# First self-attention of a two-layer decoder: the rotated copies of queries and keys made by transfers between partitions instead of by projections with swapped weights

## The edit

Each projection is made once. VectorE multiplies the same block by the cosines for the feature itself and by the sines for the neighbour; the sine parts are made first. SyncE then carries the sine parts of odd partitions to even ones and of even to odd, two transfers per tile into `turned`, and GpSimd adds the cosine part and what was carried. To leave a turn between the products and the adds, the projections run five tiles ahead instead of four (`LEAD`), with one more turn at the start, and `terms` is a ring of three. The signs of the sine table are turned about, and the two swapped weights are no longer loaded.

```diff
-    names = ["wq", "wk", "wv", "wo"] + (["wqs", "wks"] if rope else [])
+    names = ["wq", "wk", "wv", "wo"]
...
-            terms = m.sb("terms", [P, 2, 4, P])
+            terms = m.sb("terms", [P, 3, 2, 2, P])
+            turned = m.sb("turned", [P, 2, 2, P])
...
-        first, last = -5, NT + 3
+        LEAD = 5 if rope else 4
+        first, last = -LEAD - 1, NT + 3
...
         (SyncE, behind the loads)
+            for k in range(NT if rope else 0):
+                sync.wait_ge(rope_terms, 4 * (k + 1))
+                if has(k - 2):
+                    sync.wait_ge(q_ready, k - 1)
+                    sync.wait_ge(k_ready, k - 1)
+                for odd in range(2):
+                    sync.dma_start(turned[1 - odd:P:2, k % 2, :, :], terms[odd:P:2, k % 3, 1, :, :]).then_inc(rope_turned[k % 2], 16)
...
         (TensorE)
-                k = t + 4
+                k = t + LEAD
                 if has(k):
                     if has(k - 1):
                         if rope:
-                            pe.wait_ge(k_terms, 2 * k)
+                            pe.wait_ge(rope_terms, 4 * k)
...
-                    for i, n in enumerate(["wq", "wqs", "wk", "wks"] if rope else ["wq", "wk"]):
+                    for i, n in enumerate(["wq", "wk"]):
...
         (VectorE)
-                k, v = t + 4, u % 2
+                k, v = t + LEAD, (t + LEAD) % 3
                 if rope and has(k):
                     dve.wait_ge(qk_done, k + 1)
-                    if has(k - 2):
-                        dve.wait_ge(k_ready, k - 1)
-                        dve.wait_ge(q_ready, k - 1)
-                    for i in range(4):
-                        dve.scalar_tensor_tensor(
-                            terms[:, v, i, :].rearrange("p (b s) -> p b s", b=PER),
-                            p_qk[:, i * P:(i + 1) * P].rearrange("p (b s) -> p b s", b=PER), cols[:, i:i + 1],
-                            row_bc(table[:, i, :], PER), ALU.add, ALU.mult).then_inc(q_terms if i < 2 else k_terms, 1)
+                    if has(k - 3):
+                        dve.wait_ge(k_ready, k - 2)
+                        dve.wait_ge(q_ready, k - 2)
+                        dve.wait_ge(rope_turned[(k - 3) % 2], 32 * ((k - 3) // 2 + 1))
+                    for part in (1, 0):
+                        for i in range(2):
+                            dve.scalar_tensor_tensor(
+                                terms[:, v, part, i, :].rearrange("p (b s) -> p b s", b=PER),
+                                p_qk[:, i * P:(i + 1) * P].rearrange("p (b s) -> p b s", b=PER), cols[:, i:i + 1],
+                                row_bc(table[:, 2 * i + part, :], PER), ALU.add, ALU.mult).then_inc(rope_terms, 1)
...
         (GpSimd, tile t + 3 as before)
-                    pool.wait_ge(q_terms, 2 * (k + 1))
+                    pool.wait_ge(rope_turned[k % 2], 32 * (k // 2 + 1))
+                    pool.wait_ge(rope_terms, 4 * (k + 1))
...
-                    pool.tensor_tensor(qT[:, v, :], terms[:, v % 2, 0, :], terms[:, v % 2, 1, :], ALU.add).then_inc(q_ready, 1)
-                    pool.wait_ge(k_terms, 2 * (k + 1))
+                    pool.tensor_tensor(qT[:, v, :], terms[:, k % 3, 0, 0, :], turned[:, k % 2, 0, :], ALU.add).then_inc(q_ready, 1)
...
-                    pool.tensor_tensor(kT[:, v, :], terms[:, v % 2, 2, :], terms[:, v % 2, 3, :], ALU.add).then_inc(k_ready, 1)
+                    pool.tensor_tensor(kT[:, v, :], terms[:, k % 3, 0, 1, :], turned[:, k % 2, 1, :], ALU.add).then_inc(k_ready, 1)
...
-    c["c_rope8"] = np.concatenate([cos * scale, sin * scale, cos, sin], 1)
+    c["c_rope8"] = np.concatenate([cos * scale, -sin * scale, cos, -sin], 1)
```

More of the change, by code:

```diff
@@ L314, in attention @@
             table = m.sb("table", [P, 4, S])
-            cols = m.sb("cols", [P, 5])
+            cols = m.sb("cols", [P, 3])
             bo = m.sb("bo", [P, D])
@@ L334, in attention @@
         qk_done, v_done, v_copied = m.sem("qk_done"), m.sem("v_done"), m.sem("v_copied")
-        q_terms, k_terms, q_ready, k_ready, kblk_ready = (m.sem(n) for n in ("q_terms", "k_terms", "q_ready", "k_ready", "kblk_ready"))
+        rope_terms, q_ready, k_ready, kblk_ready = (m.sem(n) for n in ("rope_terms", "q_ready", "k_ready", "kblk_ready"))
+        rope_turned = m.sems("rope_turned", 2)
         s_done, maxed, exped, centred, c_exped = (m.sem(n) for n in ("s_done", "maxed", "exped", "centred", "c_exped"))
@@ L458, in _ @@
             if rope:
-                dve.tensor_copy(bvb[:, :], cols[:, 4:5].to_broadcast([P, P])).then_inc(bv_spread, 1)
+                dve.tensor_copy(bvb[:, :], cols[:, 2:3].to_broadcast([P, P])).then_inc(bv_spread, 1)
                 dve.wait_ge(bv_done, 1)
@@ L2043 @@
     arrays["w_gbl"] = np.stack([a["L1_xattn_gamma_l"], a["L1_xattn_beta_l"]], 1)
-    swap = np.arange(D) ^ 1
     for n in ("wq", "wk", "wv", "wo"):
@@ L2047 @@
         arrays["w1_" + n] = a["L1_attn_W" + n[1]].T
-    arrays["w0_wqs"], arrays["w0_wks"] = a["L0_attn_wq"][:, swap], a["L0_attn_wk"][:, swap]
     bq, bk = a["L0_attn_bq"], a["L0_attn_bk"]
-    arrays["w0_cols"] = np.stack([bq, bq[swap], bk, bk[swap], a["L0_attn_bv"]], 1)
+    arrays["w0_cols"] = np.stack([bq, bk, a["L0_attn_bv"]], 1)
     arrays["w0_bo"] = a["L0_attn_bo"]
```

## What the kernel has to compute

```python
q = (x @ wq + bq).reshape(B, S, 16, 8)      # k and v alike
def rope(x):                                 # the same for q and k
    even, odd = x[..., ::2], x[..., 1::2]
    return interleave(even * cos - odd * sin, even * sin + odd * cos)
scores = rope(q) . rope(k) / sqrt(8)  + causal mask
out = softmax(scores) @ v @ wo + bo          # x = x + out, then a norm
```

## Where the time went without the edit

| what | value |
|---|---|
| median of 3 runs | 2146.18 us (2146.11 to 2148.45) |
| profiled execution | 2146.88 us |
| its span, from first to last instruction | 2144.9 us |
| TensorE busy | 1922.7 us, 90% of the span |
| VectorE busy | 1484.4 us, 69% |
| ScalarE busy | 1440.5 us, 67% |
| GpSimd busy | 1140.4 us, 53% |
| mean granted clock of TensorE | 0.961 |

### Profiler output for the unedited kernel

The page is one execution under the profiler, slowest core; times in us unless marked ns, Lnnn a source line. Parts: engine busy times, 40 slices in busy tenths (PEclk is TensorE's granted clock), DMA queues, the critical chain, the costliest instruction groups (busy, mean ns, idle before and its releaser), DMA issues. The chain is left out here.

```text
span 2144.9 us, 62704 instructions
## 1 busy us (share of the span) xinstructions
PE 1922.7 (90%) x23592; PEld 1500.7 (70%) x23686; DVE 1484.4 (69%) x3923; ACT 1440.5 (67%) x4147; POOL 1140.4 (53%) x1477
## 2 busy tenths in 40 slices
PE   5899888399999999799969999966999999999898
PEld 2577565266666667466647888755888888888787
DVE  7699748566665556477746766657777777777567
ACT  4588645387777888488857888837666666666532
POOL 5566449378777878645532333208544544445420
PEclk9999969699999999899989999988999999999999
DMA  3000000200000000000011111110000000000101
GB/s 88 10 3 2 4 6 2 73 23 1 1 1 1 1 1 1 11 2 2 2 32 31 33 35 32 31 68 3 3 17 5 15 17 5 15 15 3 54 8 37
DMA packets 38729, 37.27 MB, mean 17 GB/s; under 512 B 7566, under 2 KB 32158, under 8 KB 38174
## 3 DMA queue, kind: packets, MB, share of 16 engines
q1 hardware_dynamic: 29214, 29.06, 4.7%
q10 hardware_dynamic: 9216, 4.20, 0.7%
HBM read 20.66 MB, written 4.19 MB: 12 GB/s over the span
## 5 line engine op out<-in xcount | busy, mean ns | idle before, releaser
L1023 POOL TENSOR_TENSOR ff_hl<-ff_hid,ff_hh 128x512 fp32r<-128x512 f32 x272 | 353.1, 1306 | 113.2 <-ACT ff_hh L1262 106.7
L1883 POOL TENSOR_TENSOR sm_zsum<-sm_zsum,sm_logits 128x512 f32<-128x512 f32 x120 | 154.7, 1289 | 276.1 <-ACT sm_logits L1909 274.4
L1191 DVE TENSOR_TENSOR ff_hid<-ff_p_b,ff_hid 128x512 f32<-128x512 f32 x240 | 164.2, 685 | 157.4 <-ACT ff_hid L1251 157.1
L1926 ACT ACTIVATE sm_sT<-sm_p_s 128x512 f32<-128x512 f32 x128 | 69.5, 595 | 221.9 <-PE sm_p_s L1719 221.9
L1251 ACT ACTIVATE ff_hid<-ff_p_h,ff_b 128x512 f32<-128x512 f32 x272 | 185.7, 683 | 48.0 <-PE ff_p_h L1079 46.7
L581 ACT ACTIVATE at_pr<-at_p_s,at_small 128x64 f32<-128x64 f32 x512 | 154.9, 329 | 62.4 <-DVE at_small L469 62.4
L1262 ACT ACTIVATE ff_hh<-ff_hid 128x512 fp32r<-128x512 f32 x272 | 170.1, 625 | 38.4 <-DVE ff_hid L1191 36.2
L1895 POOL TENSOR_TENSOR sm_logits<-sm_logits,sm_peak 128x512 f32<-128x512 f32 x128 | 163.1, 1296 | 12.5 <-ACT sm_comb L1944 11.9
L1733 PE MATMUL sm_p_l<-g_phi,g_xnT 128*128 128x256 f32 x512 | 142.2, 404 | 26.8 <-ACT sm_logits L1954 25.4
L548 POOL TENSOR_TENSOR at_kblk<-at_kT,at_heads 128x512 f32<-128x512 f32 x128 | 131.8, 1050 | 35.7 <-PE at_p_s L448 24.0
L1077 PE MATMUL ff_p_h<-ff_xh,ff_w1h 128*128 128x512 f32 x272 | 135.5, 498 | 11.3 <-ACT ff_hid L1251 7.5
(11 more groups left out here) (314 smaller groups left out, 5724.7 us busy)
## 6 DMA issues: line engine op xcount, KB each, us to landing
xa_kturn<-xa_ksin SPq DMA_DIRECT2D x128, 64.0 KB, 2.0
sm_w<-in_w_soft SPq DMA_DIRECT2D x8, 512.0 KB, 3.4
ff_whole<-in_L_ffn_rW SPq DMA_DIRECT2D x30, 128.0 KB, 2.5
early_xs<-in_x ACTq DMA_DIRECT2D x32, 64.0 KB, 1.9
ld_ctx<-in_ctx ACTq DMA_DIRECT2D x32, 64.0 KB, 2.0
x_kept<-early_xs SPq DMA_DIRECT2D x1, 2048.0 KB, 7.4
g_xnT<-x_kept SPq DMA_DIRECT2D x1, 2048.0 KB, 9.5
out_x<-sm_acc SPq DMA_DIRECT2D x8, 256.0 KB, 2.4
```

The source lines that it names most:

```text
L1023: eng.tensor_tensor(hl[:, q, :], hid[:, q, :], hh[:, q, :].bitcast(F32), ALU.subtract).then_inc(h_split, 1)
L1191: dve.tensor_tensor(h, p_b[e % 2][:, :], h, ALU.mult).then_inc(scaled, 1)
L1883: pool.tensor_tensor(z, z, logits[:, j % RING_L, :, :], ALU.add).then_inc(summed, 1)
```

## Measured

The edit hardly moved the run time (-0.25%).

The changed kernel takes 2141.65 us (median of 20 runs, 2138.43 to 2149.44), the kernel before 2148.27 beside it (20 runs, 2144.84 to 2151.25). The ratio is 0.9975, with a 95% interval from 0.9968 to 0.9982, or 5.4 us less (3.9 to 6.9). The forecast was 2140.9, 5.35 less than its starting point. The total agrees, but the sum behind it doesn't: one term, the opening, failed by 2.3 us, and about as much came from stages that the edit doesn't touch.

The account below looks back on a forecast made before the run. TensorE's own order was taken to hold middle turns at 5.83 us by a small margin, two loops of 5.66 just under it. Gains of 4.1 + 0.2 + 0.95 + 0.1 = 5.35 took 2146.18 to 2140.9, range 2138.5 to 2145.2.

Parts of the forecast that it names:

- the opening: First self-attention from its start to the fifth score maximum: 1.25 us earlier was forecast.
- The bound and the turn: Middle turns of the first self-attention: TensorE's order holds 5.83 us; two projections fewer bring 5.66.
- both loops named for 5.66: Scores, maximum, sums, reciprocal, scaled output, scores again; and VectorE's own order with the norm's GpSimd hop: 5.66 us each.
- The rival that TensorE was the whole bound: Middle turns: each of 25 gains 0.43 us, turns near 5.4, 2134 in all; chance 0.05.
- VectorE allows it: Middle turns: VectorE's products fit under the GpSimd hop and the added fourth wait costs nothing on the path.
- the 0.08: Room in us by which VectorE's products fit under the GpSimd hop of the norm in a turn.
- Turns: 25 middle turns of the first self-attention, 0.165 us less each: 4.1 us.
- Loads: Start of the stage: ten constants to load instead of twelve, 0.95 us gained, bounds 0.6 and 0.95.
- The transfers: Two per tile, issue 0.59 us each, landing 2.0, hidden with 2.4 us of cover before GpSimd's adds: cost 0.
- One more opening turn: Before the first scores: four turns of 2.43 us instead of three of 3.29, taken as 0.1 gained.
- the clock rival: Opening: with less TensorE work the fast clock comes after the first scores, 1.08 us lost, 2142.0 in all; chance 0.20.
- the four turns before that I take 0: Four early turns ahead of the one before the 25 middle turns: no gain counted, at most 0.43 us each.

Follow-up runs that it names:

- the run with the memset: Changed kernel with a memset on VectorE behind the products, one column in tiles 10 to 19, 128x256 from tile 20 on: 2148.08 us in its profiled execution.
- the first pair of profiles: One profiled execution each of the unedited kernels: 2146.88 us for the kernel before, 2139.73 for the changed one.
- the second: Both kernels run and profiled again without edit: 2148.11 us for the kernel before, 2143.87 for the changed one (ratio 0.9981).
- The filled runs: Matmuls that nobody reads put into TensorE's opening waits, in the changed kernel (2134.9 us, ratio 0.9941) and in the kernel before (2141.71, 0.9964).
- the later norm: Changed kernel with VectorE's last norm operation (L273) moved behind the next turn's three maxima operations, in both attentions: 2155.97 us, one run.

## Review

### Why the prediction was right, and where it was wrong

*The bound and the turn: right.* TensorE's order held 5.83 and 5.66 comes behind it, seen in the turns after, and in the run with doubled projections. For both loops named for 5.66 there is evidence: 5.65 with the scores, by the estimate above, and 5.66 in VectorE's order with the GpSimd hop, to which an add of GpSimd belongs that the prediction left out. The rival that TensorE was the whole bound (turns of 5.40) is excluded. The rule of the Trainium skill that was weighed there (Perfetto Trace Analysis, Identifying the Most-Contended Engine) would have given nothing per turn; 0.17 was measured, though VectorE, the engine it names, goes through nearly all of the turns afterwards without a wait that the profile lists.

*VectorE allows it: right, but the margin was mis-sized.* From L250 to L523 it takes 0.20 where it was 0.13; the 0.07 fits the fourth wait, which no run tested alone, and by the starts leaves nothing of the 0.08. The run with the memset shows that about 0.25 more could still lie there.

*Turns: 4.1 forecast, 3.60 measured.* The three long turns make the difference. *Loads: 0.95 forecast, 0.94 measured from the stage's first transfer. The transfers: right, at 0*; issue 0.58, landing 1.9.

*The opening: wrong*, by 2.3 us in the first pair of profiles and 1.7 in the second. "One more opening turn" was taken as 0.1 gained, and "against" the clock rival stood that the new opening has as dense a stretch as the old from the fourth projections on. The opening turns were right (2.44 against 2.43). But the thinner work shows behind the first scores, not ahead of them: TensorE is done with two projections sooner, waits 2.39 instead of 1.95 for the exponentials, and the clock falls to 1.2 GHz for the scores of the second tile. That is the rival "the clock comes up later" in another form, at 1.32 us up to the second maximum instead of 1.08. The filled runs show that it is the clock: 3.6 us of stage come back, against 2.2 in the kernel before, and the edit's loss in the opening turns into a gain of 0.72. The rule of the Trainium skill beside that rival (TensorE: Matmul & The Clock Gate, Part 1) fits these rows: 0.53 and 0.61 behind the wait, 1.00 throughout where the wait is filled. The first maximum, 1.05 earlier by loads and opening in the forecast, came 0.63 earlier in the first pair and 1.30 in the second, as the first scores took 1.36 and 1.99 in the kernel before and 1.80 and 1.51 in the changed one. That shortfall of the first pair can't be laid to the edit. And for "the four turns before that I take 0" nothing was said of GpSimd, whose adds lost the wait that had kept them away from VectorE's copy: 0.61 us.

*The sum.* Forecast 5.35, own stage 2.5 to 3.1. The 5.4 that was measured in the first comparison holds 2 to 3 us that are not the stage's; the second gave 4.1, whose interval takes in the stage alone. The prediction took every later stage as unchanged. Between executions these vary by 2 to 7 us each in kernels that are alike there, in the one stretch that was followed with the granted clock, so the profiles cannot say whether the mean of them moved. Whether the edit shifts that mean, or the first comparison lies high, stays open. That the total came out within 0.8 us of the forecast is luck.

### What to carry to other kernels

Where an edit thins an engine's work, look past the steady turns to the place where the engine waits longest, and read the granted clock there: here that wait grew from 1.95 to 2.39 us. When a wait goes, ask what it had kept apart; GpSimd's adds came earlier and met a copy of VectorE. And compare stages, not totals: here the total agreed with the forecast by luck while its largest miss was hidden by stages that nobody had touched.

### What the runs showed of the hardware

VectorE operations that lie beside one of GpSimd ended about 0.1 us after it, with no wait listed for that time: the copy of 0.23 took 0.54 beside an add, L273 took 0.40 beside an add and 0.17 where it started near the add's end, 1.23 beside a mask product in the second attention, and 0.62 at the end of one with the later norm. The maxima, which read the scores in PSUM, kept their 0.68 to 0.69 beside the mask products. With a fourth wait, long met, VectorE's products start 0.20 behind L250 instead of 0.13; no run tested the wait alone. Behind the sums, the reciprocal, which waits for them, starts 0.71 after their start, and the scaled output, which doesn't, 0.60. TensorE's clock came up at different times in executions of the same lines: the first scores of the kernel before took 1.36 in one and 1.99 in the other.
